# Attention of a fused graph layer: inverse row sums turned to the product's layout instead of the product turned to rows and back

## The chip, the cores and the metric

The kernel runs on one NeuronCore of a Trainium2 chip, with five engines that run side by side and meet at semaphores: TensorE (PE, its weight loads PEld), VectorE (DVE), ScalarE (ACT), GpSimd (POOL) and SyncE (SP), which issues the DMAs. The metric is the device time of the whole program in microseconds (us), the median of several runs.

## The reference

The input is 8 batches of 1024 nodes with 256 values each, and one integer adjacency matrix per batch. Layer 0 is a graph transformer block; layer 1 aggregates by edge label and ends in a gated update. Both use the same adjacency. The change lies in the attention of layer 0 (8 heads of 32 values), between the softmax and the output projection:

```
nx = _ln(x, ln1_g, ln1_b)
q = (nx @ wq + bq).reshape(b, s, H, HD).transpose(0, 2, 1, 3)      # k and v likewise
bias = jnp.where(adj_matrix > 0, 0.1 * edge_attr_matrix * adjf, -jnp.inf)[:, None]
scores = jnp.einsum('bhqd,bhkd->bhqk', q, k) / np.sqrt(HD) + bias
attn = jax.nn.softmax(scores, axis=-1)
out = jnp.einsum('bhqk,bhkd->bhqd', attn, v)
out = out.transpose(0, 2, 1, 3).reshape(b, s, d)
x1 = residual + (out @ wo + bo)
n2 = _ln(x1, ln2_g, ln2_b)
mlp = jax.nn.gelu(n2 @ w1 + b1, approximate=False) @ w2 + b2
```

Everything is computed in 32-bit floats. Where a matmul takes rounded operands, each is split into a high and a low part and three products are summed (`mm3`).

## The kernel before

A loop runs over the 8 batches. In each, the attention takes 64 slots: 8 tiles of 128 query rows by 8 heads. Four slots in a row (4 heads of a tile) are a unit, so there are 16 units, two to a tile. The order of every engine is written out by hand as a loop over steps s = 0 to 71 ("step 4 of a tile" is s mod 8 = 4). PSUM is cut into fixed areas: R0 and R1 for scores, T0 and T1 for turned probabilities, V for the value product of a unit, M for small things. Each area has a semaphore for full and one for free, and the class `Plan` numbers its uses in the order in which they are planned.

In step s, TensorE computes the scores of slot s + 2 (line 1231), a quarter of the value product of the unit before (`attend`, line 1253), and turns the probabilities of slot s (line 1240) in two halves into T0 and T1. VectorE adds the bias to the scores of slot s + 2 and finds the row maximum (line 1144), then copies T0 of slot s to SBUF (line 1166). ScalarE takes the exponential of slot s with its row sums (line 1060), and copies T1 of slot s - 1 (line 1071). In steps 0 and 4 T0 too is ScalarE's. Two buffers of `prob` hold the probabilities. The first quarter of `attend` of a unit waits for the copies of both halves of the unit's last slot.

A finished unit has its value product in V as 128 rows (4 heads by 32 values) by 128 queries. It goes to the projection like this: ScalarE copies it to `ots` (line 1076, steps 3 and 7 of a tile); TensorE turns it so that queries are rows (`turn_out`, line 1262); VectorE multiplies by the inverse row sums (line 1182, behind the reciprocal of line 1180) into `otok`; TensorE turns it back (`turn_back`, line 1266); ScalarE rounds it to the high part in `act_t` (line 1080) and VectorE makes the low part (line 1149). Two units make a tile, which TensorE projects at the end of step 7 (`project`, line 1273 and `mm3`), and VectorE adds the residual in step 0 (line 1120).

VectorE also squares and scales the next tile's edges in step 4 (`edge_square`, line 370), takes the moments of the first four tiles at step 40, and normalises them at step 58. GpSimd builds the bias of the next tile from them (`edge_bias`, lines 376 and 378); beside this it has only the inverse deviations to do. From step 64 on the MLP starts: TensorE turns the normalised rows (`turn2`, line 465), ScalarE applies scale and shift, VectorE splits into parts (`split2`, lines 409 and 410), TensorE expands from step 67 on (`expand`), ScalarE takes the GELU and VectorE splits it.

## Time and profile before

| | |
|---|---|
| median of the runs (least, most) | 2779.74 us (2778.6, 2785.91) |
| span of the profiled execution | 2775.7 us |
| PE, PEld busy | 90%, 70% |
| DVE, ACT, POOL busy | 64%, 51%, 29% |
| TensorE's mean granted clock | 0.966 |
| value product copied to `ots`, line 1076 | 128 times, 278 ns each |
| scaling into `otok`, line 1182 | 128 times, 292 ns each |
| high part by ACT, line 1080; low part by DVE, line 1149 | 128 times, 271 and 281 ns each |

The median of the runs stands 4.0 us above the span; the difference is what lies before the first and behind the last profiled instruction, and the spread of the runs. TensorE is busy for most of the time, but its matmuls overlap, so what a step costs it is read as the distance between the starts of the same instruction in two steps, not as busy time. The start of the turning of slot s's probabilities (line 1240) is the mark used here.

### The profile page before, as it was taken

How to read it: one execution, taken by the hardware profiler on the slowest of the kernel's cores; microseconds unless marked ns; L12 is line 12 of the kernel's file. 1: busy time of each engine (PE TensorE's matmuls, PEld its weight loads, DVE VectorE, ACT ScalarE, POOL GpSimd, SP SyncE). 2: the span in 40 equal slices, each digit the busy share in tenths (PEclk: the TensorE clock that was granted, in tenths of full speed). 3: DMA queues.
4: the chain of work that ended last, by engine and by line, in shares of the span. 5: the costliest groups of instructions: out<-in, count | busy, mean ns of one | idle time of the engine just before them, and what ended most of it. 6: DMA issues, size and time to landing. Idle time of an engine off the chain costs nothing. (4 is left out here: it accounts for less than half of the span.)

```text
span 2775.7 us, 57517 instructions
## 1 busy us (share of the span) xinstructions
PE 2502.0 (90%) x21760; PEld 1953.2 (70%) x21760; DVE 1786.3 (64%) x3946; ACT 1420.3 (51%) x2776; POOL 792.0 (29%) x716
## 2 busy tenths in 40 slices
PE   4999889998899997998989989899898998989988
PEld 3668756687566875667756687567876678666776
DVE  5786448864588545885568745587556874568644
ACT  3774238742377324772257722576326762267522
POOL 1321243213431134211433114331153311533014
PEclk9999989999899998999989999899999999999999
DMA  7212131122411224121141211413114121231213
GB/s 244 86 49 92 58 107 58 41 92 60 113 55 44 84 62 125 42 89 54 46 125 55 98 42 36 137 43 113 47 30 124 55 100 54 57 99 53 92 56 80
DMA packets 185509, 214.87 MB, mean 77 GB/s; under 512 B 14026, under 2 KB 151763, under 8 KB 182867
## 3 DMA queue, kind: packets, MB, share of 16 engines
q1 hardware_dynamic: 185170, 210.45, 24.5%
q8 instruction: 202, 3.31, 0.5%
q14 instruction: 137, 1.11, 0.1%
HBM read 150.62 MB, written 31.46 MB: 66 GB/s over the span
## 5 line engine op out<-in xcount | busy, mean ns | idle before, releaser
L1144 DVE CUSTOM_DVE_ANT_0 psum<-psum,bias 128x1024 f32<-128x1024 f32 x512 | 629.4, 1231 | 278.3 <-PE psum L1231 268.1
L1240 PE MATMUL psum<-ident,prob 128*128 128x128 f32 x4096 | 571.7, 284 | 10.6 <-DVE pt L1166 10.4
L1060 ACT ACTIVATE prob<-psum,negmax 128x1024 f32<-128x1024 f32 x512 | 572.0, 1117 | 13.7 <-DVE negmax L1144 13.7
L1240 PEld LDWEIGHTS psum<-ident,prob 128*128 128x128 f32 x4096 | 453.0, 143 | 117.2 <-issue 115.7
L1071 ACT ACTIVATE pt<-psum 128x512 f32<-128x512 f32 x640 | 369.4, 597 | 200.8 <-PE psum L1240 200.8
L1231 PE MATMUL psum<-late_or_stacks 96*128 96x512 f32 x1024 | 377.5, 453 | 87.8 <-ACT prob L1060 45.0
L376 POOL TENSOR_SCALAR bias<-adj_i 128x1024 f32<-128x1024 int32 x65 | 245.7, 3779 | 736.6 <-DVE negmax L1144 555.0
L1253 PE MATMUL psum<-pt,vtok 128*32 128x128 f32 x8192 | 328.2, 279 | 3.2 <-DVE pt L1166 3.1
L433 ACT ACTIVATE tmp<-psum,cols 128x256 f32<-128x256 f32 (+1 forms) x388 | 199.4, 528 | 246.7 <-PE psum L453 123.3
L1253 PEld LDWEIGHTS psum<-pt,vtok 128*32 128x32 f32 x8192 | 193.2, 109 | 179.1 <-issue 173.2
L1166 DVE COPY pt<-psum 128x512 f32<-128x512 f32 x384 | 264.7, 689 | 13.8 <-PE psum L1240 13.8
L1231 PEld LDWEIGHTS psum<-late_or_stacks 96*128 96x128 f32 x1024 | 165.9, 202 | 114.7 <-ACT prob L1060 68.3
L772 PE MATMUL psum<-hid_r,n_mask 128*128 128x258 f32 x512 | 140.1, 305 | 50.7 <-DVE n_mask L490 32.0
L451 PE MATMUL psum<-n_mask,weights 128*128 128x256 f32 x512 | 158.9, 310 | 23.3 <-ACT tmp L433 18.2
L378 POOL TENSOR_TENSOR bias<-bias,edge 128x1024 f32<-128x1024 f32 x65 | 155.1, 2386 | 9.2 <-DVE peaks L370 3.9
L451 PE MATMUL psum<-weights,wide 128*128 128x256 f32 x512 | 151.2, 295 | 0.0
L452 PE MATMUL psum<-weights,wide 128*128 128x256 f32 x512 | 144.6, 282 | 0.0
L453 PE MATMUL psum<-weights,wide 128*128 128x256 f32 x512 | 144.5, 282 | 0.0
L452 PE MATMUL psum<-n_mask,weights 128*128 128x256 f32 x512 | 144.2, 282 | 0.0
L453 PE MATMUL psum<-n_mask,weights 128*128 128x256 f32 x512 | 144.0, 281 | 0.0
L772 PEld LDWEIGHTS psum<-hid_r,n_mask 128*128 128x128 f32 x512 | 106.3, 208 | 52.1 <-issue 52.1
L559 POOL TENSOR_TENSOR gates<-x,tn 128x256 f32<-128x256 f32 x64 | 54.3, 848 | 308.2 <-ACT tn L615 308.2
(144 smaller groups left out, 4870.3 us busy)
## 6 DMA issues: line engine op xcount, KB each, us to landing
late_or_stacks<-late_weights SPq DMA_DIRECT2D x16, 2560.0 KB, 12.0
adj_i<-in_adj SPq DMA_DIRECT2D x65, 512.0 KB, 4.0
adj_i<-in_adj_t SPq DMA_DIRECT2D x64, 512.0 KB, 4.1
late_or_stacks<-qk_parts SPq DMA_DIRECT2D x216, 128.0 KB, 2.4
late_or_stacks<-q_parts SPq DMA_DIRECT2D x195, 128.0 KB, 2.6
q_parts<-qk_parts SPq DMA_DIRECT2D x34, 512.0 KB, 4.1
xin<-in_x SPq DMA_DIRECT2D x9, 1024.0 KB, 5.2
out_y<-x SPq DMA_DIRECT2D x64, 128.0 KB, 1.7
```

Of the source, the lines that this page charges most:

```text
L376: link(pool.tensor_scalar(bias[:, slot, :], adj_i[:, slot, :], 0.0, NEG, ALU.is_le, ALU.mult))
L451: pe.matmul(dst, lhs[HI], rhs[HI], start=first, stop=False)
L452: pe.matmul(dst, lhs[HI], rhs[LO], start=False, stop=False)
L453: return pe.matmul(dst, lhs[LO], rhs[HI], start=False, stop=last)
L772: pe.matmul(dst, mask[:, n % 4, k, :], hid_r[:, k, HI, :], start=(k == 0), stop=False)
L1060: act.activation(prob[:, s % 2, :], plan.room(("s", s)), ACT.Exp, bias=negmax[:, s:s + 1], scale=-1.0, accum_out=rowsum[:, s:s + 1]).then_ ...
L1071: act.activation(pt[:, u % 2, h, 4 * i:4 * i + 4, :].rearrange("p k q -> p (k q)"), plan.room(("t", s - 1, i)), ACT.Copy).then_inc(plan.fr ...
L1144: dve.tensor_tensor_reduce(plan.room(("s", s)), plan.room(("s", s)), bias[:, t % 2, :], -1.0, BIG, ALU.add, ALU.min, negmax[:, s:s + 1]).t ...
L1166: dve.tensor_copy(pt[:, u % 2, h, 0:4, :].rearrange("p k q -> p (k q)"), plan.room(("t", s, 0))).then_inc(plan.free_sem(("t", s, 0)), 1)
L1231: ins = pe.matmul(plan.room(("s", s))[:, i * 512:(i + 1) * 512], qstack[:, t % 2, h, :], kstack[:, h, i * 512:(i + 1) * 512], start=True, ...
L1240: ins = pe.transpose(plan.room(("t", s, i))[:, k * P:(k + 1) * P], prob[:, s % 2, (4 * i + k) * P:(4 * i + k + 1) * P], ident[:, :])
L1253: ins = pe.matmul(plan.room(("pv", u))[h * HD:(h + 1) * HD, 0:P], vtok[:, k, (4 * g + h) * HD:(4 * g + h + 1) * HD], pt[:, u % 2, h, k, :] ...
```

## The change

The unit's product stays in the layout that the projection wants, and the inverse row sums are brought to it. VectorE takes the reciprocals one unit's step earlier (step 1 or 5 of a tile); GpSimd spreads each of a unit's 4 columns over 32 (`spread_inverse`); TensorE turns the result, 128 by 128, into M (`turn_inverse`, step 2 or 6); ScalarE copies that to `inverse` (step 3 or 7). VectorE multiplies V by `inverse` into `ots` (`out_scaled`, step 0 or 4), and GpSimd makes both parts (`split_out`). The projection moves from the end of step 7 to the end of the following step 0, the residual from step 0 to step 1, `edge_square` from step 4 to step 5, the moments from step 40 to 41. GpSimd's bias work is now queued behind the first `split_out` and `spread_inverse` of a tile. Per unit, TensorE has one turn in place of two, ScalarE one copy in place of two, VectorE one pass in place of two, GpSimd three new instructions.

```diff
         for u in range(UNITS):
             plan.add(("pv", u), "V")
-            plan.add(("otok", u), "M")
-            plan.add(("ot", u), "M")
-            if u % 2:
-                plan.add(("wo", u // 2), "M")
+            plan.add(("by_row", u), "M")
+            if u % 2 == 0 and u:
+                plan.add(("wo", u // 2 - 1), "M")
+        plan.add(("wo", TT - 1), "M")
...
-                    for t in range(1, TT):
-                        if t >= 2:
-                            pool.wait_ge(scored, HEADS * (t - 1))
-                        edge_bias(pool, link, t - 1, t % 2, (t + 1) // 2)
-                    for blk in range(NBLK):
-                        inverse_deviation(4 * blk, 4)
+                    def spread_inverse(u):
+                        pool.wait_ge(rows_inverse, u + 1)
+                        if u >= 2:
+                            plan.full_of(pool, ("by_row", u - 2))
+                        pool.tensor_copy(by_row[:, u % 2, :, :],
+                                         rinv[:, 4 * u:4 * u + 4].rearrange("p (h a) -> p h a", a=1).broadcast_to([P, 4, HD])).then_inc(rows_spread, 1)
+
+                    def split_out(u):
+                        at = slice((u // 2) * P, (u // 2 + 1) * P)
+                        plan.free_of(pool, ("pv", u))
+                        link(pool.tensor_copy(act_t[:, HI, u % 2, at], ots[:, u % 2, :]))
+                        pool.tensor_tensor(act_t[:, LO, u % 2, at], ots[:, u % 2, :], act_t[:, HI, u % 2, at].bitcast(F32),
+                                           ALU.subtract).then_inc(out_parts, 1)
+
+                    for t in range(TT + 1):
+                        if t >= 1:
+                            split_out(2 * t - 2)
+                            spread_inverse(2 * t - 1)
+                        if t + 1 < TT:
+                            if t >= 1:
+                                pool.wait_ge(scored, HEADS * t)
+                            edge_bias(pool, link, t, (t + 1) % 2, (t + 2) // 2)
+                        if t == TT - 2:
+                            inverse_deviation(0, 4)
+                        if t >= 1:
+                            split_out(2 * t - 1)
+                        if t < TT:
+                            spread_inverse(2 * t)
+                    inverse_deviation(4, 4)
...
                         if s % 4 == 3 and 7 <= s < SLOTS + 4:
                             u = (s - 7) // 4
-                            plan.full_of(act, ("pv", u))
-                            act.activation(ots[:, u % 2, :], plan.room(("pv", u))[:, 0:P], ACT.Copy).then_inc(plan.free_sem(("pv", u)), 1)
-                        if s % 4 == 2 and s >= 10:
-                            u = (s - 10) // 4
-                            plan.full_of(act, ("ot", u))
-                            act.activation(act_t[:, HI, u % 2, (u // 2) * P:(u // 2 + 1) * P], plan.room(("ot", u))[:, 0:P],
-                                           ACT.Copy).then_inc(ot_hi, 1)
+                            plan.full_of(act, ("by_row", u))
+                            if u >= 2:
+                                plan.free_of(act, ("pv", u - 2))
+                            act.activation(inverse[:, u % 2, :], plan.room(("by_row", u))[:, 0:P], ACT.Copy).then_inc(plan.free_sem(("by_row", u)), 1)
...
+                    def out_scaled(u):
+                        plan.full_of(dve, ("pv", u))
+                        plan.free_of(dve, ("by_row", u))
+                        if u >= 2:
+                            dve.wait_ge(out_parts, u - 1)
+                        dve.tensor_tensor(ots[:, u % 2, :], plan.room(("pv", u))[:, 0:P], inverse[:, u % 2, :],
+                                          ALU.mult).then_inc(plan.free_sem(("pv", u)), 1)
...
-                        if s % 8 == 4 and s // 8 + 2 < TT:
+                        if s % 8 == 5 and s // 8 + 2 < TT:
...
-                        if s % 8 == 0 and s >= 16:
+                        if s % 8 == 1 and s >= 16:
                             residual(s // 8 - 2)
-                            if s == 40:
+                            if s == 41:
                                 moments(x1, range(4))
                         if s % 4 == 0 and s >= 8:
                             u = (s - 8) // 4
+                            out_scaled(u)
+                        if s % 4 == 1 and s >= 5 and s < SLOTS + 4:
+                            u = (s - 5) // 4
                             plan.free_of(dve, ("s", 4 * u + 3))
-                            link(dve.reciprocal(rinv[:, 4 * u:4 * u + 4], rowsum[:, 4 * u:4 * u + 4]))
...
-                        if s % 4 == 2 and s >= 10:
-                            out_low((s - 10) // 4)
+                            dve.reciprocal(rinv[:, 4 * u:4 * u + 4], rowsum[:, 4 * u:4 * u + 4]).then_inc(rows_inverse, 1)
...
+                    def turn_inverse(u):
+                        plan.unit_clear(pe, ("by_row", u))
+                        pe.wait_ge(rows_spread, u + 1)
+                        pe.transpose(plan.room(("by_row", u))[:, 0:P], by_row[:, u % 2, :, :].rearrange("p h d -> p (h d)"),
+                                     ident[:, :]).then_inc(plan.full_sem(("by_row", u)), 1)
...
-                        plan.free_of(pe, ("ot", 2 * t + 1))
+                        pe.wait_ge(out_parts, 2 * t + 2)
...
-                        if s % 4 == 0 and s >= 8:
-                            turn_out((s - 8) // 4)
-                        if s % 4 == 1 and s >= 9:
-                            turn_back((s - 9) // 4)
-                        if s % 8 == 7 and s >= 15:
-                            project((s - 15) // 8)
+                        if s % 4 == 2 and 6 <= s < SLOTS + 4:
+                            turn_inverse((s - 6) // 4)
+                        if s % 8 == 0 and s >= 16:
+                            project(s // 8 - 2)
+                    project(TT - 1)
```

VectorE's queue in steps 4 to 6 of a tile, in the middle of a batch, before the change (an ISA row on `psum,negmax` is a slot's bias and maximum, one on `edge,peaks` is `edge_square`, a COPY to `pt` is that of T0):

```order
L1144 ISA psum,negmax<-psum,bias 128x1024 [waits bias_ready,full_R0]
L1144 ISA negmax 128x1
L370 ISA edge,peaks<-adj_i 128x1024 [waits bias_ready,adj_in1]
L370 ISA peaks 128x1
L1180 RECIPROCAL rinv<-rowsum 128x4 [waits free_R1]
L1182 TENSOR_TENSOR otok<-psum,rinv 128x128 [waits full_M,dve_step]
L1144 ISA psum,negmax<-psum,bias 128x1024 [waits bias_ready,full_R1]
L1144 ISA negmax 128x1
L1166 COPY pt<-psum 128x512 [waits full_V,full_T0]
L1144 ISA psum,negmax<-psum,bias 128x1024 [waits bias_ready,full_R0]
L1144 ISA negmax 128x1
L1166 COPY pt<-psum 128x512 [waits full_V,full_T0]
```

The same queue and steps after the change (the new lines 1169, 1194, 1211 and 373 are the old 1144, 1166, 1180 and 370; line 1178 is `out_scaled`):

```order
L1169 ISA psum,negmax<-psum,bias 128x1024 [waits bias_ready,full_R0]
L1169 ISA negmax 128x1
L1178 TENSOR_TENSOR ots<-psum,inverse 128x128 [waits out_parts,free_M,full_V]
L1169 ISA psum,negmax<-psum,bias 128x1024 [waits bias_ready,full_R1]
L1169 ISA negmax 128x1
L1194 COPY pt<-psum 128x512 [waits full_V,full_T0]
L373 ISA edge,peaks<-adj_i 128x1024 [waits bias_ready,adj_in1]
L373 ISA peaks 128x1
L1211 RECIPROCAL rinv<-rowsum 128x4 [waits free_R1]
L1169 ISA psum,negmax<-psum,bias 128x1024 [waits bias_ready,full_R0]
L1169 ISA negmax 128x1
L1194 COPY pt<-psum 128x512 [waits full_V,full_T0]
```

`edge_square` and the reciprocal have moved from ahead of the score of slot s + 3 and of a copy to behind that copy, and stand directly ahead of the next score and the copy of step 6.

TensorE's queue from the first quarter of the last unit's value product (step 64) to the first `expand` (step 67), before the change (line 465 is `turn2`, 1262 and 1266 are the two turns of the unit before the last):

```order
L1253 MATMUL psum<-pt,vtok 32x128 x8
L465 MATMUL psum<-ident,z 128x128 x8
L1262 MATMUL psum<-ident,ots 128x128
L1253 MATMUL psum<-pt,vtok 32x128 x8
L1266 MATMUL psum<-ident,otok 128x128
L1253 MATMUL psum<-pt,vtok 32x128 x16
L451 MATMUL psum<-n2_mask,weights 128x256
L452 MATMUL psum<-n2_mask,weights 128x256
```

The same stretch after the change (line 468 is `turn2`, 1294 and 454 to 456 on `weights,act_t` are the projection of the tile before the last, 1287 is `turn_inverse` of the last unit):

```order
L1278 MATMUL psum<-pt,vtok 32x128 x8
L468 MATMUL psum<-ident,z 128x128 x8
L1294 MATMUL psum<-rows,ones 128x256
L454 MATMUL psum<-weights,act_t 128x256
L455 MATMUL psum<-weights,act_t 128x256
L456 MATMUL psum<-weights,act_t 128x256
L454 MATMUL psum<-weights,act_t 128x256
L455 MATMUL psum<-weights,act_t 128x256
L456 MATMUL psum<-weights,act_t 128x256
L1278 MATMUL psum<-pt,vtok 32x128 x16
L1287 MATMUL psum<-ident,by_row 128x128
L1278 MATMUL psum<-pt,vtok 32x128 x8
```

The projection stands behind `turn2` (it was ahead of the stretch, in step 63), and the turn of the last unit's inverse sums stands ahead of the last quarter of the value product and of the first `expand`.

VectorE's queue behind the last copy of the slots, before the change (the rows on `n2_mask` are `split2`):

```order
L1166 COPY pt<-psum 128x512 [waits full_V,full_T0]
L1120 TENSOR_TENSOR x1<-psum,xin 128x256 [waits full_M]
L1180 RECIPROCAL rinv<-rowsum 128x4 [waits free_R1,free_M]
L1182 TENSOR_TENSOR otok<-psum,rinv 128x128 [waits full_M,dve_step]
L409 CAST n2_mask<-tmp 128x512 [waits free_T0,full_V]
L410 TENSOR_TENSOR n2_mask<-tmp,n2_mask 128x512 [waits dve_step]
L409 CAST n2_mask<-tmp 128x512 [waits free_T1]
L410 TENSOR_TENSOR n2_mask<-tmp,n2_mask 128x512 [waits dve_step]
```

The same queue after the change, from the last two copies on:

```order
L1194 COPY pt<-psum 128x512 [waits full_V,full_T0] x2
L1178 TENSOR_TENSOR ots<-psum,inverse 128x128 [waits out_parts,free_M,full_V]
L412 CAST n2_mask<-tmp 128x512 [waits free_T0,full_V]
L413 TENSOR_TENSOR n2_mask<-tmp,n2_mask 128x512 [waits dve_step]
L412 CAST n2_mask<-tmp 128x512 [waits free_T1]
L413 TENSOR_TENSOR n2_mask<-tmp,n2_mask 128x512 [waits dve_step]
L1145 TENSOR_TENSOR x1<-psum,xin 128x256 [waits full_M]
L1211 RECIPROCAL rinv<-rowsum 128x4 [waits free_R1,free_M]
```

The residual and the last reciprocal now follow `split2`; before, the residual preceded it, with the reciprocal of the unit before the last, whose own turn lay four steps later.

## Rows read from the trace of the kernel before

**Rows 1.** Waits of the whole run; in all, times, longest (us).

```profile
PEld psum L1231 <- ACT prob L1060: 68.3, 81, 2.6
PEld psum L1262 <- DVE x L1120: 14.4, 48, 0.3
```

**Rows 2.** Timeline where a unit ends inside a tile; start, duration (us).

```profile
138.57 1.09 PE L1240 MATMUL psum<-ident,prob 128*128 128x128 f32 x8
...
139.70 0.60 ACT L1071 ACTIVATE pt<-psum 128x512 f32<-128x512 f32 x1 [0.31 <-PE psum L1240]
...
140.68 1.09 PE L1240 MATMUL psum<-ident,prob 128*128 128x128 f32 x8
...
140.81 0.28 ACT L1076 ACTIVATE ots<-psum 128x128 f32<-128x128 f32 x1 [0.52 <-PE psum L1253]
140.99 1.11 ACT L1060 ACTIVATE prob<-psum,negmax 128x1024 f32<-128x1024 f32 x1
...
142.24 0.73 PE L1231 MATMUL psum<-late_or_stacks 96*128 96x512 f32 x2 [0.47 <-ACT prob L1060]
...
142.90 0.64 PE L1253 MATMUL psum<-pt,vtok 128*32 128x128 f32 x16
...
143.48 1.09 PE L1240 MATMUL psum<-ident,prob 128*128 128x128 f32 x8
...
145.65 1.09 PE L1240 MATMUL psum<-ident,prob 128*128 128x128 f32 x8
```

**Rows 3.** Timeline where one tile passes into the next.

```profile
130.65 1.09 PE L1240 MATMUL psum<-ident,prob 128*128 128x128 f32 x8
...
133.47 1.23 DVE L1144 CUSTOM_DVE_ANT_0 psum<-psum,bias 128x1024 f32<-128x1024 f32 x1 [1.43 <-PE psum L1231]
...
133.94 1.09 PE L1240 MATMUL psum<-ident,prob 128*128 128x128 f32 x8
...
134.62 0.42 DVE L1120 TENSOR_TENSOR x<-psum,xin 128x256 f32<-128x256 f32 x1
134.63 1.09 ACT L1071 ACTIVATE pt<-psum 128x512 f32<-128x512 f32 x2 [0.88 <-PE psum L1240]
...
135.09 0.33 PE L1262 MATMUL psum<-ident,ots 128*128 128x128 f32 x1
```

**Rows 4.** Timeline of VectorE in step 5 of a tile.

```profile
146.86 0.69 DVE L1166 COPY pt<-psum 128x512 f32<-128x512 f32 x1
...
147.46 1.22 DVE L1144 CUSTOM_DVE_ANT_0 psum<-psum,bias 128x1024 f32<-128x1024 f32 x1
```

**Rows 5.** Timeline of VectorE at the moments of step 40.

```profile
173.63 1.41 DVE L1101 BATCH_NORM_STATS2 stats<-x 128x6 f32<-128x256 f32 x4
...
175.07 0.38 DVE L1104 BATCH_NORM_AGGREGATE mv<-stats 128x2 f32<-128x6 f32 x4
```

**Rows 6.** Timeline behind the last slot of a batch.

```profile
564.29 1.09 PE L1240 MATMUL psum<-ident,prob 128*128 128x128 f32 x8
...
567.10 1.09 PE L465 MATMUL psum<-ident,z 128*128 128x128 f32 x8
...
570.53 0.69 DVE L410 TENSOR_TENSOR n_mask<-tmp,n_mask 128x512 fp32r<-128x512 f32 x1
...
571.28 0.39 PE L451 MATMUL psum<-n_mask,weights 128*128 128x256 f32 x1 [0.38 <-DVE n_mask L410]
```

**Rows 7.** Groups of GpSimd's instructions by line: busy us, mean ns.

```profile
L1033 POOL CAST hid_r<-x 128x256 fp32r<-128x256 f32 x64 | 25.5, 398 | 297.5 <-DVE x L1211 297.5
...
L937 POOL MEMSET ident<- 128x128 f32 x1 | 0.2, 205 | 0.0
```

**Rows 8.** Timeline of GpSimd's conversion, and VectorE's pass beside one.

```profile
127.81 3.63 POOL L376 TENSOR_SCALAR bias<-adj_i 128x1024 f32<-128x1024 int32 x1 [13.17 <-DVE negmax L1144]
...
416.32 1.23 DVE L370 CUSTOM_DVE_ANT_0 edge<-adj_i 128x1024 f32<-128x1024 int32 x1 [0.34 <-DMA adj_i<-in_adj]
416.37 4.67 POOL L376 TENSOR_SCALAR bias<-adj_i 128x1024 f32<-128x1024 int32 x1 [17.39 <-DMA adj_i<-in_adj]
```

More of the change, by code:

```diff
@@ L202, in gated_graph_layers @@
             prob = a.enter_context(nc.sbuf_tensor("prob", [P, 2, S], F32))
+            inverse = a.enter_context(nc.sbuf_tensor("inverse", [P, 2, P], F32))
+            by_row = a.enter_context(nc.sbuf_tensor("by_row", [P, 2, 4, HD], F32))
             ots = a.enter_context(nc.sbuf_tensor("ots", [P, 2, P], F32))
-            otok = a.enter_context(nc.sbuf_tensor("otok", [P, 2, 4, HD], F32))
         with ExitStack() as a:
@@ L218, in gated_graph_layers @@
             gates = a.enter_context(nc.sbuf_tensor("gates", [P, 2, 2 * D], F32))
-        ctx.enter_context(nc.sbuf_tensor("phase_area", [P, 14880], F32))
+        ctx.enter_context(nc.sbuf_tensor("phase_area", [P, 15104], F32))
         psum = ctx.enter_context(nc.psum_tensor("psum", [P, 8 * 512], F32))
@@ L273, in gated_graph_layers @@
         scored = sem("scored")
-        ot_hi = sem("ot_hi")
+        rows_inverse = sem("rows_inverse")
+        rows_spread = sem("rows_spread")
+        out_parts = sem("out_parts")
         hid_parts = sem("hid_parts")
@@ L284, in gated_graph_layers @@
         batch_sems = [*full.values(), *free.values(), x_in, *adj_in, late_in,
-                      ln_mv, ln_rstd, mv1_ready, rstd1_ready, z1_ready, z2_ready, kq_hi, edge_ready, split_done, dve_step, pool_step, bias_ready, scored, ot_hi, hid_parts,
+                      ln_mv, ln_rstd, mv1_ready, rstd1_ready, z1_ready, z2_ready, kq_hi, edge_ready, split_done, dve_step, pool_step, bias_ready, scored, rows_inverse, rows_spread, out_parts, hid_parts,
                       ht_hi, mask_ready, w_ready, agg_hi, tanh_done, gru_out, z3_ready, y_ready]
@@ L1145, in score @@
                                                  ALU.min, negmax[:, s:s + 1]).then_inc(scored, 1)
-                    def out_low(u):
-                        dve.wait_ge(ot_hi, u + 1)
-                        dve.tensor_tensor(act_t[:, LO, u % 2, (u // 2) * P:(u // 2 + 1) * P], plan.room(("ot", u))[:, 0:P],
-                                          act_t[:, HI, u % 2, (u // 2) * P:(u // 2 + 1) * P].bitcast(F32),
-                                          ALU.subtract).then_inc(plan.free_sem(("ot", u)), 1)
+                    def out_scaled(u):
[5 more added lines that the diff above has]
+                                          ALU.mult).then_inc(plan.free_sem(("pv", u)), 1)
                     score(0)
```

12 lines of the change are left out of this document (removed).

## The prediction

> **What bounds the kernel now.** The shares of busy time come first on the page: PE 90%, DVE 64%, ACT 51%, POOL 29%. They say that TensorE leads, not what a step costs, as its matmuls overlap. So I read the timeline of one steady tile and measure from the start of one turning of probabilities (T(s), line 1240) to the next. A plain step takes 140.68 - 138.57 = 2.11 us; a step with one more 128x128 turn takes 145.65 - 143.48 = 2.17, so a turn costs 0.06 [rows 2]. A step with the projection takes 133.94 - 130.65 = 3.29, so the projection costs 1.18 [rows 3].
>
> Two stalls of TensorE belong to the part that is changed. At the end of a unit inside a tile, T(3) to T(4) takes 143.48 - 140.68 = 2.80, which is 0.69 over a plain step: ScalarE waits 0.52 for the finished value product, copies it at 140.81, starts the exponential only at 140.99, and the scores that need its area wait for it until 142.24 [rows 2]. It happens once in each tile: in tiles 1 to 7 at step 3, in tile 0 at step 7 (in the others the projection covers step 7). The table of waits has 68.3 us of scores behind the exponential in 81 waits; 64 of 0.69 make 44 of it [rows 1]. The second: the turn of the product in step 0 waits for the residual to clear M, 48 times in all, 14.4 / 48 = 0.30 each [rows 1], seen at 135.09 behind VectorE's 134.62 [rows 3]. A steady tile is thus 8 x 2.11 + 1.18 + 0.69 + 0.30 + 4 x 0.06 = 19.29 us.
>
> **What goes.** Counted per batch, up to T(63). The 0.69 stall goes 8 times: 5.5. ScalarE's new copy waits for a turn that TensorE issued a step earlier, so it starts right behind the copy of T1, about 140.2 on this clock, the exponential some 0.17 later, and its area is free 1.25 later (142.24 - 140.99 [rows 2]), at 141.6, where the scores would come anyway. The residual's stall goes 6 times: 1.8, since no turn follows in step 0. 28 turns become 15: 13 x 0.06 = 0.8. In all 8.1. The passes that VectorE and ScalarE lose bring nothing more by themselves: both have idle time, and TensorE sets the pace.
>
> **What is late next.** (a) The first quarter of a unit's value product waits for ScalarE's copy of T1 of the slot before. That half is ready 139.70 - 138.57 = 1.13 behind its T, the copy takes 0.60, and the release 142.24 - 140.99 - 1.11 = 0.14: 1.87 behind T. TensorE alone would be there 2.11 less the 0.58 from value product to turning (143.48 - 142.90), at 1.53 [rows 2]. So 0.34 are lost where a unit starts. Before, the 0.69 or the projection hid this; now neither stands in between. 14 units from step 8 on: 4.8. (At step 4 nothing was hidden before.)
>
> (b) VectorE's pass over the edges now stands between two copies. T0 is ready 134.63 - 133.94 = 0.69 behind T(5) [rows 3]; the copy takes 0.60 to the next start (147.46 - 146.86) [rows 4], the edges 1.23 [rows 8], the reciprocal 0.1 to 0.2 by the two-column and four-column passes (the aggregates of four tiles take 0.38 together [rows 5]), the score 134.62 - 133.47 = 1.15 [rows 3], the copy 0.69 [rows 4], its release 0.14: 4.6. TensorE would need 2.11 + 2.17 = 4.28 from T(5) to T(7). 0.3 a tile, in the 6 tiles that have the edges: 1.8. The turn of the inverse sums in step 6 is close too: the reciprocal ends 0.69 + 0.60 + 1.23 + 0.16 = 2.7 behind T(5), the spreading comes on top, and TensorE asks some 2.11 + 1.0 = 3.1 behind T(5), as the turn is queued behind T(6) of 1.09 [rows 2]. Its price is open, as no spreading ran before. Its ends are 0.205 (a fill of 128x128) and 0.398 (a cast of 128x256) [rows 7]; I take 0.3, and 0.1 for each hand-over. TensorE then waits some 0.1, inside the 0.3 that VectorE costs it anyway.
>
> (c) The moments at step 41 now have a copy ahead of them: behind T(41) 0.69 + 0.60 + residual 0.42 + 1.41 + 0.38 [rows 3 to 5] + reciprocal 0.1 + score 1.15 + copy and release 0.83 = 5.6 against 4.28: 1.3. Before, at step 40, the same sum starts at the score, 0.47 ahead of T(40) (133.94 - 133.47), and reaches T(42) at 5.2 against 4.6: 0.6. Net 0.7. The four normalisations at step 58 keep their place, but (a) is now behind them: between 0 and 1.3 (the moments' price), and I take 0.5.
>
> (d) The end of a batch. `turn2` came 567.10 - 564.29 = 2.81 behind T(63), the last low half of its split 570.53 - 567.10 = 3.43 later, and the second half of the first expansion at 571.28, 6.99 behind T(63) [rows 6]. Now the projection is behind `turn2`, which comes at 1.87 + 0.57 = 2.4. The last low half starts at 5.9 and ends at 6.6. Only then VectorE adds the residual (0.42) and takes the last reciprocal: 7.1. GpSimd spreads it: 7.5. TensorE turns it at 7.6, and behind that turn in its queue stand the last quarter of the value product (0.6) and the whole first expansion. The expansion starts at 8.3, its second half at 8.7 in place of 7.0. 1.7 later, and all of the MLP behind it. Some comes back, as the last unit's two turns and the wait for VectorE between them are gone among the expansions: I take 0.3, between 0 and 0.6. Net 1.4.
>
> (e) GpSimd's parts of the product and its later bias cost nothing: bias for the next tile starts behind the second reciprocal of a tile, some 5.5 into it, and takes about 3.6 and 2.4; it is asked for at the end of the tile. The adjacency DMAs that wait for it are still a tile ahead.
>
> On (e) a rule can be weighed. GpSimd's conversion takes 3.63, but 4.67 where VectorE's pass over the edges (1.23) had begun 0.05 before it [rows 8]: it was held for 1.04. The Trainium skill (SBUF — State Buffer, "Who interferes with whom") says that a VectorE instruction with two SBUF inputs and a GpSimd instruction that reads SBUF exclude each other, and that the later one waits for the whole of the earlier. The edges' pass is such an instruction, and by that rule the trace agrees. By the walk above GpSimd's bias ends near 11.7 of a tile, its split near 12.7, and the edges start near 13.4, so the rule adds nothing to the sum; where they meet, it is a rival.
>
> **The sum.** Per batch -5.5 - 1.8 - 0.8 + 4.8 + 1.8 + 0.7 + 0.5 + 1.4 = +1.1; with the roundings of (b) at their lower values (reciprocal 0.1, edges 1.15 from start to start) it is +0.6. I take +0.85, times 8 batches = +6.8. The profiled span of 2775.7 becomes 2782.5; with the 4.0 that the median of 2779.74 has above it, 2786.5 us. 0.3% of this kernel is 8.3 us, about what a measurement can tell from no change, so "the same" is 2771.4 to 2788.1. The forecast lies inside, near its upper edge.
>
> **Rivals.**
> 1. *The hidden wait of (a) isn't there or stays hidden.* If the first quarter starts without waiting for ScalarE, 4.8 a batch come back: +0.85 - 4.8 = -4, times 8 = -32: 2748. For it: the wait never shows in the trace before. Against: it can't have shown, as another wait was longer at each place where it could. 0.12.
> 2. *VectorE absorbs (b)*, because its passes overlap more than the starts show: +0.85 - 1.8 = -0.95 a batch, -8 in all: 2772. For it: the 0.3 is the rest of a sum of seven terms, each good to a few hundredths. 0.08.
> 3. *The path over GpSimd is slow* (slower on the other side). Reciprocal, spreading, turn, copy is a chain over four engines, and TensorE stands in its queue at the turn. Place: step 6 of each tile and step 66. It decides once spreading with its hand-overs takes over 0.7; then each 0.1 more costs 0.1 at 7 tiles and at the end. At 0.74 for the spreading itself (twice the cast) it is +0.3 x 7 + 0.4 = 2.5 a batch, 20 in all: 2807. For it: GpSimd has never read such a spread operand here. Against: a fill of the same size takes 0.2. 0.12.
> 4. *VectorE's edges meet GpSimd's split.* If GpSimd runs 0.8 later than I think, the edges wait up to 0.4 for its reading instruction, directly ahead of the 0.3 of (b): 0.3 x 6 x 8 = 14 more: 2801. It is the rule named above. 0.08.
>
> **How the numbers follow.** My forecast has 0.60, with an own range of 2777 to 2796; of that 0.38 lie within 0.3% and 0.22 above. Rival 1 gives 0.12 faster; rival 2 0.05 same, 0.03 faster; rivals 3 and 4 0.20 slower. Faster 0.15, same 0.43, slower 0.42. The range of 8 in 10 leaves out rival 1 and the far end of rival 3: 2766 to 2804.
>
> **What would show it.** T(3) to T(4) at 2.44 and not 2.80 or 2.11, with a wait of line 1278 for ScalarE's copy; T(7) to T(8) the same, and the 3.29 now from T(0) to T(1). T(5) to T(7) at 4.5 to 4.6. T(41) to T(43) at 5.6. From T(63) to the second half of the first expansion 8.7, with TensorE waiting about 2 us for GpSimd's row spread at line 1287. GpSimd's spreading between 0.2 and 0.4. A steady tile of 19.0 to 19.2. If tiles come out near 18.2, rival 1 holds; if line 1287 waits in step 2 as well, rival 3; if the edges' pass starts late while GpSimd is reading, rival 4. If the end of a batch isn't later than before, (d) was wrong, and the time would be near 2775.

## The result: 2930.14 us, 5.4% slower, and the profile after

The changed kernel takes 2930.14 us (2927.12 to 2933.69 in 4 runs); the kernel before, on the same chip, 2779.17 (2777.03 to 2785.91). The ratio is 1.0535, with a 95% interval of 1.0517 to 1.0552. The forecast was 2786.5, in a range of 2766 to 2804: the kernel became slower by 151 us where 7 were forecast. All the runs compared here were in the fast state, in which the executions of a kernel agree closely.

The busy shares and the granted clock of the changed kernel, from its page and its view of cores:

```profile
PE 2491.1 (85%) x21632; PEld 1953.6 (67%) x21632; DVE 1747.7 (60%) x3818; ACT 1399.3 (48%) x2648; POOL 922.6 (32%) x1100
...
core 0: 2925.8 us, clock 0.959
```

PE falls from 90% to 85% though it has less to do. The added time is idle time. The table of waits of the changed kernel (engine, line waited for, us in all, times, longest) names it:

```profile
PEld psum L1278 <- DVE ots L1178: 233.9, 120, 2.7
...
PE psum L1278 <- DVE ots L1178: 177.2, 112, 2.3
```

Such a wait did not exist before, where the wait of TensorE behind another engine with the largest total was that for the exponential [rows 1]. Line 1278 is the value product, 1178 is `out_scaled`. The 112 waits are the unit starts of steps 8 to 60, 14 in a batch: 1.53 us each, and 2.29 at step 60, which follows the normalisations. The timeline of the changed kernel at one of them (start, duration, engine, line):

```profile
137.13 1.23 DVE L1169 CUSTOM_DVE_ANT_0 psum<-psum,bias 128x1024 f32<-128x1024 f32 x1
...
138.28 0.28 DVE L1178 TENSOR_TENSOR ots<-psum,inverse 128x128 f32<-128x128 f32 x1
138.62 0.64 PE L1278 MATMUL psum<-pt,vtok 128*32 128x128 f32 x16 [1.53 <-DVE ots L1178]
138.63 0.30 POOL L1038 CAST act_t<-ots 128x128 fp32r<-128x128 f32 x1 [4.59 <-DVE ots L1178]
139.19 1.09 PE L1265 MATMUL psum<-ident,prob 128*128 128x128 f32 x8
```

The chain is short. V is a single area. The first quarter of the next unit's product begins with `plan.unit_clear(pe, ("pv", u))`: it must not overwrite V before V was read. Before, ScalarE read V into `ots` a step earlier (140.81 in [rows 2], ahead of the unit start at 142.90). Now VectorE's `out_scaled` reads it, one step later, and in VectorE's queue it stands behind the pass over the scores of slot s + 2 (line 1169, 1.23 us), which TensorE issues immediately ahead of that very quarter. So TensorE makes the scores, and waits until VectorE has gone over them and then multiplied V.

Where the 150.1 us between the two spans lie is found from the start of the turning of slot 0 and of slot 63 in each batch (us; the first number is summed over 8 batches, the others as named):

| | slot 0 to 63, 8 batches | slot 63 to next slot 0, mean of 7 | ahead of the first | behind the last |
|---|---|---|---|---|
| before | 1202.2 | 188.02 | 77.3 | 180.1 |
| after | 1326.2 | 191.16 | 77.6 | 183.9 |
| added | 124.0 | 7 x 3.14 = 22.0 | 0.3 | 3.8 |

The 124 are the unit starts, less what the change saves elsewhere. Median distances of one turning to the next, by the step of a steady tile (tile 3; us), with the first experiment and the fastest kernel beside it:

| step to step | 0-1 | 1-2 | 2-3 | 3-4 | 4-5 | 5-6 | 6-7 | 7-8 | tile |
|---|---|---|---|---|---|---|---|---|---|
| before | 2.46 | 2.17 | 2.11 | 2.80 | 2.17 | 2.17 | 2.11 | 3.28 | 19.27 |
| after | 3.29 | 2.07 | 2.17 | 3.70 | 2.07 | 2.10 | 2.39 | 3.63 | 21.42 |
| `e1_scale_first` | 3.28 | 2.07 | 2.17 | 2.45 | 2.07 | 2.10 | 2.39 | 2.42 | 18.95 |
| `e9_spread_norms` | 2.07 | 2.10 | 2.17 | 2.21 | 2.06 | 2.10 | 2.17 | 3.29 | 18.17 |

The other 26 us are the ends of the batches. The end of the second batch in the changed kernel, where slot 63 is turned at 604.42:

```profile
606.29 0.64 PE L1278 MATMUL psum<-pt,vtok 128*32 128x128 f32 x16 [0.78 <-ACT pt L1099]
606.87 1.09 PE L468 MATMUL psum<-ident,z 128*128 128x128 f32 x8
...
611.36 0.18 DVE L1211 RECIPROCAL rinv<-rowsum 128x4 f32<-128x4 f32 x1
611.60 0.29 POOL L1031 COPY by_row<-rinv 128x128 f32<-128x128 f32 x1 [4.69 <-DVE rinv L1211]
...
612.03 0.30 PE L1287 MATMUL psum<-ident,by_row 128*128 128x128 f32 x1 [1.85 <-POOL by_row L1031]
...
613.30 0.28 PE L454 MATMUL psum<-n_mask,weights 128*128 128x256 f32 x1
```

The second half of the first expansion starts 613.30 - 604.42 = 8.88 behind slot 63, against 6.99 before [rows 6]. This is the place, and nearly the size, that the prediction gave. Behind it something more is lost in half of the batches, which the prediction did not have. The view of windows shows it, first behind the same wait in batch 0 (from 252.60, where the turn that waited stands at 250.90), then in batch 1 (from 613.70). The columns are the width, busy us of PE, PEld, DVE, ACT, POOL with counts, the granted clock, and the DMA's share and GB/s:

```profile
252.60:259.50 6.90, 6.19 (x30) 5.90 (x29) 3.20 (x10) 3.55 (x6) 0.76 (x2) 0.51 0.11 46
...
613.70:620.50 6.80, 5.61 (x43) 5.09 (x42) 4.47 (x13) 4.50 (x8) 0.91 (x2) 1.00 0.07 31
```

In batch 0 the granted clock falls to 0.51 of full, the lower of TensorE's two levels (1.2 GHz), for 6.8 us. It falls 1.8 us behind the end of the idle time, with TensorE at work again, and 30 matmuls are done where batch 1 does 43. The last projection comes 18.1 us behind slot 63 in the four batches with such a spell, 16.13 in the other four, 14.67 in the kernel before: 3.4 and 1.5 more. From slot 63 to the next slot 0 it is 192.36 with the spell and 190.26 without, against 188.02 before. So of the 2.24 us that a batch without the spell loses, 1.46 are there at its last projection; the other 0.78 lie further on and were not traced (in the kernel before, this distance itself varies from 187.3 to 188.6).

### The profile page after: what moved, and what is told of

Its sections match the earlier page's. It is cut to its first block and busy times, and to the rows that moved or that the text cites. A ratio compares the mean times of both kernels' runs of the same rounds, so it can differ in the third digit from the quotient of the medians.

```text
span 2925.8 us, 57613 instructions
## 1 busy us (share of the span) xinstructions
PE 2491.1 (85%) x21632; PEld 1953.6 (67%) x21632; DVE 1747.7 (60%) x3818; ACT 1399.3 (48%) x2648; POOL 922.6 (32%) x1100
## 5 line engine op out<-in xcount | busy, mean ns | idle before, releaser
L1031 POOL COPY by_row<-rinv 128x128 f32<-128x128 f32 x128 | 37.3, 291 | 533.5 <-DVE rinv L1211 533.5
L454 PE MATMUL psum<-n_mask,weights 128*128 128x256 f32 x512 | 162.9, 318 | 17.0 <-ACT tmp L436 16.3
L1038 POOL CAST act_t<-ots 128x128 fp32r<-128x128 f32 x128 | 38.0, 297 | 380.8 <-DVE ots L1178 380.8
L454 PE MATMUL psum<-weights,wide 128*128 128x256 f32 x512 | 151.2, 295 | 0.0
L455 PE MATMUL psum<-n_mask,weights 128*128 128x256 f32 x512 | 149.0, 291 | 0.0
L456 PE MATMUL psum<-n_mask,weights 128*128 128x256 f32 x512 | 148.7, 290 | 0.0
L455 PE MATMUL psum<-weights,wide 128*128 128x256 f32 x512 | 144.6, 282 | 0.0
```

Of the source, the lines that this page charges most:

```text
L454: pe.matmul(dst, lhs[HI], rhs[HI], start=first, stop=False)
L455: pe.matmul(dst, lhs[HI], rhs[LO], start=False, stop=False)
L456: return pe.matmul(dst, lhs[LO], rhs[HI], start=False, stop=last)
```

## The experiments

Two theories stood after the result. Theory A: V's release alone makes the 124 us; all the rest is as the prediction had it. Its rival: a step of the new chain over GpSimd (spreading, turn, ScalarE's copy) holds VectorE up.

### V released ahead of the score

```diff
+                        if s % 4 == 0 and s >= 8:
+                            out_scaled((s - 8) // 4)
                         if s + 2 < SLOTS:
                             score(s + 2)
...
-                        if s % 4 == 0 and s >= 8:
-                            u = (s - 8) // 4
-                            out_scaled(u)
```

> The changed kernel with one move: VectorE multiplies the finished product (and so frees the one area V) ahead of the score of its step, not behind it. Theory A, the area V: in the changed kernel the first quarter of each new unit waits until V is free, and that comes behind a score which itself can only start when TensorE has made it just before, 0.75 + 1.15 + 0.28 + 0.1 behind the scores; so the 1.53 us wait of TensorE for line 1178 (120 times, 177 us on PE) goes, T(3) to T(4) falls from 3.70 to about 2.44 (now ScalarE's copy of T1 is last), and the time falls by some 14 x 1.2 x 8 = 135 to 2795, within 2780 to 2810. Theory B, GpSimd's chain or VectorE's load is what costs: the products are scaled by the same engines in the same number, so T(3) to T(4) stays above 3.3 and the time above 2890.

Measured: 2787.74 us (ratio 1.0029, interval 1.0018 to 1.0040). The order of two passes on VectorE is worth 142 us. Slots 0 to 63 take 1192.2 us in 8 batches, where the changed kernel takes 1326.2. T(3) to T(4) is 2.45, the prediction's 2.44. This kernel's timeline at a unit start between two tiles, and then at one inside a tile, with the turning of the slot before it:

```profile
131.07 0.28 DVE L1178 TENSOR_TENSOR ots<-psum,inverse 128x128 f32<-128x128 f32 x1
...
131.27 1.22 DVE L1169 CUSTOM_DVE_ANT_0 psum<-psum,bias 128x1024 f32<-128x1024 f32 x1
131.40 0.38 PEld L1277 LDWEIGHTS psum<-pt,vtok 128*32 128x32 f32 x16 [0.75 <-DVE ots L1178]
131.40 0.64 PE L1277 MATMUL psum<-pt,vtok 128*32 128x128 f32 x16 [0.31 <-DVE ots L1178]
...
139.50 1.09 PE L1264 MATMUL psum<-ident,prob 128*128 128x128 f32 x8
140.63 0.60 ACT L1099 ACTIVATE pt<-psum 128x512 f32<-128x512 f32 x1 [0.31 <-PE psum L1264]
140.80 0.28 DVE L1178 TENSOR_TENSOR ots<-psum,inverse 128x128 f32<-128x128 f32 x1
141.37 0.64 PE L1277 MATMUL psum<-pt,vtok 128*32 128x128 f32 x16 [0.27 <-ACT pt L1099]
```

Between tiles the wait is 0.31 in place of 1.53, still for V. Inside a tile it is 0.27, and what ends it is ScalarE's copy of T1: the quarter starts 141.37 - 139.50 = 1.87 behind the turning, the 1.87 of the prediction's (a). The table of waits has both:

```profile
PE psum L1277 <- DVE ots L1178: 26.8, 64, 1.1
...
PE psum L1277 <- ACT pt L1099: 19.1, 56, 0.8
```

Theory A holds, the rival falls: GpSimd's chain is the same in both.

### The wait for T1 put off to the third quarter, on top of that

Only the third and fourth quarter read what T1's copy brings.

```diff
                         if quarter == 0:
                             plan.unit_clear(pe, ("pv", u))
                             plan.free_of(pe, ("t", 4 * u + 3, 0))
+                        if quarter == 2:
                             plan.free_of(pe, ("t", 4 * u + 3, 1))
```

> As the run with the product scaled ahead of the score, and the first quarter of a unit's value product waits only for the copy of T0 of the slot before; the copy of T1 is waited for in the third quarter, which is the first that reads it. If ScalarE's copy of T1 is what ends last at a unit's start once V is free in time (the 0.34 of the prediction), T(3) to T(4) falls from 2.44 to about 2.28, where the release of V (0.69 + 0.60 + 0.29 + 0.1 = 1.7 behind T, and 0.57 to the next turning) is last, and the time is 14 x 0.16 x 8 = 18 us less than without it. If V is already last there, no difference within 3 us.

Measured: 2777.17 (0.9985, 0.9975 to 0.9995), 10.6 less than the first experiment; T(3) to T(4) is 2.21. So the wait for ScalarE's copy of T1, the prediction's term (a), is real at the unit starts inside a tile: of the 0.38 over a plain step of 2.07, 0.24 come back, and V's release holds the other 0.14. At the unit starts between tiles nothing comes back (2.42 as in the first experiment), since V's release is last there, VectorE being late behind the edges. The copy of T1 was last at 6 of the 14 starts: 6 x 0.24 x 8 = 11.5 us, where the expectation had counted all 14 with 0.16 each, 18 us. The timeline of this kernel inside a tile:

```profile
140.80 0.28 DVE L1178 TENSOR_TENSOR ots<-psum,inverse 128x128 f32<-128x128 f32 x1
141.13 0.38 PEld L1278 LDWEIGHTS psum<-pt,vtok 128*32 128x32 f32 x16 [0.47 <-DVE ots L1178]
```

### The last reciprocal ahead of the split, on top of the first

```diff
-                        if s % 4 == 1 and s >= 5 and s < SLOTS + 4:
-                            u = (s - 5) // 4
+                        if s == SLOTS or (s % 4 == 1 and s >= 5 and s < SLOTS):
+                            u = (s - 5) // 4 if s < SLOTS else UNITS - 1
```

> As the run with the product scaled ahead of the score, and the reciprocal of the last unit stands ahead of the split of the turned rows (step 64) instead of behind it and the residual (step 65). If the end of a batch is late because TensorE waits at the last turn of inverse sums (1.85 us in the trace of the changed kernel), that wait goes, the table load of the GELU comes 7.7 to 8.0 behind T(63) in place of 9.47, and the time is 1.6 x 8 = 13 us less, up to 20 if the lower clock seen there in half of the batches goes too. If the expansion is late for another reason (the projection behind turn2), less than 4 us.

Measured: 2779.9 (0.9994, 0.9981 to 1.0007), 7.8 less than the first. ScalarE's table load behind the first expansion comes 8.85 us behind slot 63 in all batches (9.47 in the changed kernel at the least, 7.70 before), and the last projection at 15.5. No batch has a spell of lowered clock there. The batch's tail was held by the reciprocal behind the split, but not by it alone. The timeline at the last turn of inverse sums in this kernel, with the residual ahead of it:

```profile
568.83 0.42 DVE L1145 TENSOR_TENSOR x<-psum,xin 128x256 f32<-128x256 f32 x1
569.30 0.33 PE L1286 MATMUL psum<-ident,by_row 128*128 128x128 f32 x1 [1.19 <-DVE x L1145]
```

TensorE still waits 1.19 us, in every batch, now for the residual of the tile before the last. The turn is written into M, M still holds that tile's projection, and the residual that reads it stands behind the split in VectorE's queue. It is the same kind of wait as that for V, on the other single area. It is why less came back than was expected: the table load at 8.85 less these 1.19 would be at 7.66, near the 7.70 of the kernel before, and in `e7_all_moves` below, where the residual is back ahead of the split, it is at 7.69.

### The projection back in step 7; the edges back in step 4

Both on top of the second experiment (scaling first, T1 in the third quarter). The first puts the projection at the end of step 7, the residual in step 0 and the moments at step 40, as before the change. The second puts `edge_square` in step 4 again and GpSimd's bias ahead of its first split of a tile.

> As the run in which the first quarter waits for T0 alone, with the projection back at the end of step 7, the residual in step 0 and the moments in step 40. The projection then covers the wait at a unit's start: T(7) to T(8) plus T(8) to T(9) falls from 2.42 + 3.28 to 3.28 + 2.11 in 7 places (2.2 a batch), and the moments no longer have a copy ahead of them (0.7 a batch): 2.9 x 8 = 23 us less, 2754. If the projection hides nothing, only the moments' 6 us come.

> As the run in which the first quarter waits for T0 alone, and VectorE's pass over the edges is back in step 4 (ahead of the score of step 5), with GpSimd's bias work ahead of the parts of the product, as it must be for that. If the pass between two copies costs what the prediction's (b) says, T(6) to T(7) falls from 2.39 to 2.17 and T(7) to T(8) from 2.42 to about 2.21: 0.43 x 5.5 x 8 = 19 us less, 2758. If GpSimd's order is what TensorE waits for there, or GpSimd is too late for the earlier turns, no gain or a loss, and waits at line 1287 grow.

Measured: 2756.02 (0.9911, 0.9885 to 0.9937) and 2756.13 (0.9913, 0.9895 to 0.9932), each 21 less than the second experiment. With the projection in step 7, T(7) to T(8) is 3.26 and T(0) to T(1) 2.07: the projection covers one of the two unit starts of a tile. With the edges in step 4, T(6) to T(7) is 2.17 (2.39 with them in step 5) and T(7) to T(8) 2.21 (2.42): VectorE's lateness was paid twice in a tile. The prediction's (b) is real, and there was no need for it: both moves cost time.

### All of these together, and VectorE's bundles spread out

> The changed kernel with all five moves: product scaled ahead of the score, first quarter waiting for T0 alone, edges in step 4 with GpSimd's bias first, projection in step 7 with the residual in step 0, last reciprocal ahead of the split. If the prediction's terms other than the area V are right and add up, a steady tile is 18.2 to 18.4 (19.28 before) and the time 2725 to 2738. If the gains overlap (VectorE or ScalarE is next as the bound), 2740 to 2755.

Measured: 2722.8 (0.9790, 0.9769 to 0.9811), somewhat less than expected. In its table of waits the value product's line 1277 has

```profile
PEld psum L1277 <- issue: 147.5, 416, 0.4
...
PEld psum L1277 <- DVE ots L1177: 37.0, 64, 1.3
...
PE psum L1277 <- DVE ots L1177: 7.2, 8, 0.9
```

The matmuls themselves wait for V at one unit start in a batch, step 60 behind the normalisations, where they waited at 14. The weight loads ahead of them still wait for V at 8 starts in a batch: T(3) to T(4) stays at 2.21, 0.14 over the step that follows it. The kernel's table load comes at 7.69 behind slot 63 and its last projection at 14.35 in every batch, against 7.70 and 14.67 before. On this, the row statistics and the normalisations were taken apart (the lines with a minus are those of the changed kernel):

```diff
-                            if s == 41:
-                                moments(x1, range(4))
+                            if t < 4:
+                                ins = dve.bn_stats(stats[:, t, :], x1[:, t, :])
...
+                        if SLOTS - 6 <= s < SLOTS - 2:
+                            i = s - (SLOTS - 6)
+                            normalise(z[:, i, :], x1, i, z2_ready)
```

> e7 (all moves, 2722.8 us) and two bundles of small VectorE work spread out: the row statistics of tiles 0 to 3 are taken one by one behind each residual instead of four together at step 40, and the four normalisations of a batch stand one each in steps 58 to 61 instead of two pairs. Theory: VectorE's bundles still set steps T(40) to T(42) and T(59) to T(60), as in the changed kernel; these then fall to the ordinary 2.2 us, some 0.5 and 0.85 us in each batch, together about 10 us: 2712 us (2707 to 2718). Rival: the bundles lie in VectorE's slack by now and the time stays at 2722 (within 0.3%).

Measured: 2714.68 (0.9766, 0.9746 to 0.9786), the fastest kernel here, 63 us below the 2777.98 of the kernel before in the same comparison. T(41) to T(42) falls from 2.76 to 2.10, T(59) to T(60) from 3.07 only to 2.53. The two steps make 1.2 us a batch, 10 in all, as expected; the time alone, 8 us less, lies within the bounds of both the theory and its rival. Slots 0 to 63 take 1134.5 against 1149.7 us, of which a part is given back in the rest of the batch (188.94 against 187.73). In four batches the granted clock is at its lower level for 3.4 us from 9.6 to 10.0 behind slot 63 on, and their last projection comes 1.3 later than in the others. This is the view of windows in batch 0 of this kernel, and then the same stretch of the kernel without this edit:

```profile
228.00:231.20 3.20, 3.20 (x16) 3.20 (x17) 2.24 (x7) 1.01 (x3) 0.76 (x2) 0.50 0.10 41
...
230.60:233.80 3.20, 3.20 (x25) 2.97 (x26) 3.06 (x10) 1.56 (x4) 0.91 (x2) 1.00 0.08 35
```

Ahead of it TensorE has the same idle times in both kernels, none over 1.19 us, and the second has no such spell in any batch.

### GpSimd's spreading done twice, on top of the first

`by_row` is written a second time from the first result, so that the path from the reciprocal to the turn is one small instruction longer; the value is the same.

> e1 (scaling first, 2787.7 us) with GpSimd's spreading of the inverses done twice, the second on the first's result, so that its path is longer by one 0.29 us copy and its link at each of the 16 halves of a batch. Theory (path of the half mostly hidden, open only at the tail and a little at the step behind the turning): the tail waits 0.33 us longer at the bias product, T(6) to T(7) 0.1 longer at most tiles: some 0.5 to 1 us a batch, +4 to +10 us: 2795 us (2790 to 2799). Rival 3 of the prediction (GpSimd's path stands open in every half): 0.33 us x 16 x 8 = 42 us, 2830 us.

Measured: 2809.39 (1.0108, 1.0088 to 1.0128), 22 more than the first experiment: between the two expectations. The timeline of this kernel:

```profile
148.28 0.17 DVE L1212 RECIPROCAL rinv<-rowsum 128x4 f32<-128x4 f32 x1
...
148.52 0.29 POOL L1031 COPY by_row<-rinv 128x128 f32<-128x128 f32 x1 [1.75 <-DVE rinv L1212]
148.87 0.30 POOL L1033 COPY by_row<-rinv 128x128 f32<-128x128 f32 x1
149.31 0.30 PE L1288 MATMUL psum<-ident,by_row 128*128 128x128 f32 x1 [0.28 <-POOL by_row L1033]
```

T(6) to T(7) grows from 2.39 to 2.65, so of the added 0.35 (148.87 - 148.52) some 0.26 show: with the edges in front GpSimd's path has less than 0.1 us to spare in step 6. T(2) to T(3) stays at 2.17, so in step 2 it has more than 0.35. So the threshold of the prediction's rival 3, put at 0.7 for spreading and hand-overs, lies at 0.58: from the end of the reciprocal at 148.45 to the turn at 149.31 it is 0.86, and TensorE waited for 0.28 of these.

### The copy to `ots` behind the exponential, in the kernel before

```diff
+                        if s % 4 == 0 and 8 <= s <= SLOTS or s == SLOTS + 3:
+                            u = (s - 7) // 4
+                            plan.full_of(act, ("pv", u))
+                            act.activation(ots[:, u % 2, :], plan.room(("pv", u))[:, 0:P], ACT.Copy).then_inc(plan.free_sem(("pv", u)), 1)
...
-                        if s % 4 == 3 and 7 <= s < SLOTS + 4:
-                            u = (s - 7) // 4
-                            plan.full_of(act, ("pv", u))
-                            act.activation(ots[:, u % 2, :], plan.room(("pv", u))[:, 0:P], ACT.Copy).then_inc(plan.free_sem(("pv", u)), 1)
```

> The kernel before with one move: ScalarE copies the finished product out of V behind the exponential of the next step, not ahead of it. Theory A (each unit's start is bound by whatever releases V or T1 last, and the exponential delayed by ScalarE's wait cost 0.69): the exponential is no longer held, V is free some 0.3 us before it is asked for, so T(3) to T(4) falls from 2.80 to 2.45 where ScalarE's copy of T1 is last: 8 x 0.35 x 8 = 22 us less than before, 2757, within 2750 to 2765. If the 0.69 had another cause, or V is now late (as in the changed kernel), the time is 2780 or more.

Measured: 2761.89 (0.9933, 0.9911 to 0.9956). T(3) to T(4) is 2.45, not 2.80. So the 0.69 stall was what the prediction said: ScalarE waits for the product with an exponential queued behind. The half that stays is the wait for T1, in the old layout too, as the next experiment shows. A move of one small copy gives 19 us (2780.59 to 2761.89) without any of the change.

### The wait for T1 in the third quarter, in the kernel before

The first has the copy moved too, the second has the later wait alone; in the third the first quarter waits as ever, and the third quarter waits once more.

> The kernel before with ScalarE's copy of the product behind the exponential, and the first quarter waiting only for the copy of T0, that of T1 in the third quarter. T(3) to T(4) falls from 2.45 to 2.11 to 2.17 if nothing else is last there: 8 x 0.3 x 8 = 19 us less than with the copy's move alone, 2743. If V's release is last (ScalarE's copy ends about 1.2 behind the exponential's start), T(3) to T(4) stays at 2.3 or more.

> The kernel before, with TensorE waiting for ScalarE's copy of T1 only at the third quarter of a unit instead of the first; nothing else. Theory A: in the kernel before the start of a unit waits for V, which ScalarE frees with its copy behind the same exponentials, so the earlier wait for T1 costs nothing, T(3) to T(4) stays 2.80 and the time stays (2775 to 2784). Rival: the start of the second layer comes 3.3 us late in each batch in every kernel with this wait in the third quarter and ScalarE's copy of V, as in b2: then +26 us, 2805.

> The kernel before, with the first quarter of a unit's value product waiting for both halves of the probabilities as ever, and its third quarter waiting once more for T1, which by then has long been copied. No wait can last longer by it, no work is moved; TensorE only has one more wait in its program in each of the 16 units, as in b2 and b3. Theory (the length or the layout of TensorE's program makes the start of the second layer late): TensorE's pause ahead of the first aggregate product (line 772 of the kernel before) grows from 6.5 to about 10 us in each batch, and the time is that of b3, 2806 us (2798 to 2815). Rival (it is where the first quarter's wait stands that matters): the pause stays at 6.5 and the time at 2778 (within 0.3%).

Measured: 2771.81 (0.9970, 0.9959 to 0.9981), 2808.48 (1.0110, 1.0080 to 1.0140) and 2781.85 (0.9995, 0.9983 to 1.0008). The first missed its 2743 by 29 us; in the other two the rivals' times came (2805 and 2778). Within the attention the first two do what was expected: T(3) to T(4) is 2.11 with both edits, and 2.80 with the later wait alone. But each batch loses 3.3 us at another place, the start of the second layer, over 70 us behind slot 63. The kernel with the later wait alone, the mask that the first aggregate product needs, and that product:

```profile
299.40 0.69 DVE L490 TENSOR_SCALAR n_mask<-adj_i 128x1024 fp32r<-128x1024 int32 x1 [5.61 <-issue]
303.31 0.29 PEld L772 LDWEIGHTS psum<-hid_r,n_mask 128*128 128x128 f32 x1 [10.19 <-issue]
303.31 0.58 PE L772 MATMUL psum<-hid_r,n_mask 128*128 128x258 f32 x1 [9.98 <-issue]
```

The same with the copy moved alone:

```profile
297.95 0.69 DVE L490 TENSOR_SCALAR n_mask<-adj_i 128x1024 fp32r<-128x1024 int32 x1 [5.36 <-issue]
...
298.68 0.55 PE L772 MATMUL psum<-hid_r,n_mask 128*128 128x258 f32 x1 [6.54 <-DVE n_mask L490]
```

Here TensorE starts as the mask is there; in the other it starts 3.2 us behind the mask, and the trace shows nothing that it waits for. The third kernel has the wait in the third quarter like the other two, but keeps the early one; it has no such delay (pauses of 6.8 at the most). So a wait in the third quarter does not by itself bring the delay. It doesn't settle whether the length or layout of TensorE's program does: its trace has as many recorded semaphore instructions of the waiting line as the kernel before (465), and the two kernels with the moved wait have one fewer in each batch (457). The same move in the changed layout has one fewer as well, and no delay. The cause stays open.

## Why the prediction was wrong

**The step that failed** is (a) of "What is late next". It asked what the first quarter of a unit waits for, and answered with ScalarE's copy of T1 alone. That quarter has three waits: the two halves of the last slot, and `unit_clear` of V. The third never shows as a wait in the trace before, where ScalarE's copy to `ots` stands a step earlier; the change gave V's release to another engine and a later step. All that was needed was there ahead of the result: the price of a pass over scores, 1.15 from its start to that of the next [rows 3], and `out_scaled` behind it in VectorE's queue, as the order shown with the change has it for step 4. Put together for the unit start shown above: the pass starts at 137.13, as soon as its scores are there, `out_scaled` 1.15 later, and the quarter 0.34 behind that; this is the wait of 1.53. With 3.70 and 3.63, where (a) gave 2.44 and the first experiment has 2.45 and 2.42, it costs 1.2 us more at 14 units in 8 batches: 134 us of the 144 that the forecast missed. It costs the same 134 by the two traces (1326.2 - 1192.2).

**The other terms**, read with V's release mended (`e1_scale_first`, 2787.74 against 2786.5 forecast):
- (a) itself: right inside a tile, T(3) to T(4) of 2.45 against 2.44, with ScalarE's copy of T1 as the releaser and 1.87 from the turning. Between tiles 2.42 is near 2.44 by luck: there V's release behind the edges is last, and the later wait for T1 brings nothing back.
- The 0.69 stall: right, shown by the copy moved alone.
- (b) the edges: T(5) to T(7) is 2.10 + 2.39 = 4.49, against 4.6 forecast and 4.28 without a loss: 0.2 in place of 0.3 a tile.
- (c) T(41) to T(43) is 2.07 + 3.44 = 5.51 against 5.6. T(59) to T(60) is 3.33, against 3.18 in the kernel before: 0.15 where 0.5 was taken for the normalisations.
- Spreading: 291 ns against an estimate of 300, between its ends of 205 and 398 [rows 7].
- (d) mis-sized: 1.4 a batch forecast, 3.1 measured from slot 63 to the next slot 0. Its own walk was right: 8.88 to the expansion's second half against 8.7, and the last projection 1.5 later in the batches without a spell of lowered clock. That TensorE's clock would be granted lower for a while behind this stretch was not in the sum: 2 us in each of four batches, 8 in all. The residual's hold on M, behind the same split, was not named either; it would have left 1.19 us of waiting with the reciprocal in time.
- That (d) was too small was made good by an attention that is 1.2 us a batch shorter than before, where 0.3 was forecast; a plain step takes 2.07 in place of 2.11. That 2787.74 is near 2786.5 is in part luck, these two errors against each other.

**The rivals.** 1 (no wait at the unit start) fell, as the later wait for T1 brought 0.24 back at a start inside a tile; 2 fell with T(5) to T(7) at 4.49. 3 names a path that is almost, but not, open in step 6. 4 did not come: in the changed kernel the edges' pass waits for no instruction of GpSimd, and takes 1.216 on average, 1.222 before. The case on the slower side that did come was none of them. The range left out a wait on a single area, though the change puts a new reader on it.

## What to carry to other kernels

When an edit gives the reading of a buffer to another engine, list every wait of the next writer, the clear of the area included, and walk each back through the queue of the engine that now gives it free: what stands ahead of it there, and does that depend on the waiting engine's last instruction? A wait that never shows in the trace is not absent; it was only never the last. And an in-order queue makes the place of a 0.28 us pass worth 142 us, which the list of added and removed work doesn't show.

## What the runs showed of the hardware

- An idle time of TensorE of 1.85 us in a tail was followed in four of eight batches by 6.8 us at a granted clock of 0.51; with the wait shortened to 1.19 (`e4_early_last_inverse`) in none. But in `e9_spread_norms`, with no idle time over 1.19 there, four batches had 3.4 us of it, and in `e7_all_moves`, with the same idle times, none. What decides it is not shown.
- The moved wait of `b3_half_only` put a pause of 9.0 to 10.0 us, in place of 6.1 to 6.5, at a far place of TensorE's program, with no releaser in the trace: 3.3 us a batch, 26 us in all. An edit at one place may be paid at another that it does not touch.
- GpSimd's prices for small work, 128 times each at 128 x 128: 291 ns for the spread copy; 297 for the conversion, which ScalarE did in 271; 461 for the difference of two operands, which VectorE did in 281.
